# The layer norm of the first expert block moved into the last pair of the attention stage

### Which function is being tuned?

```python
h = W[x] + scale * (A[x] @ B)
h = h + attention(layernorm(h))      # 16 heads, causal
xf = layernorm(h)                    # eps 1e-5, over 256 features
scores = sigmoid(xf @ router_w.T)
topk_idx, w = route(scores, bias)    # 4 experts of 16
h = h + silu(xf @ sg.T) * (xf @ su.T) @ sd.T + routed(xf, topk_idx, w)
```

### Which lines change?

The buffers and semaphores of the second norm are made outside both stages. The statistics of block 0 are taken in the last pair of the attention, by VectorE between the masks of the last sequence and the norm of the attention of the one before; GpSimd's power comes after its last piece of weights, and ScalarE's norm after its last copy. The normed rows go into a buffer that holds the gathered rows of the embedding before (`emb_rows`, `a_rows`). In the expert stage the transposes of block 0 come first; the router's halves and the statistics of block 1 come behind the halves of `xT`, and TensorE's waits for the router and the constants move from ahead of block 0 to its first logits.

```diff
+def second_norm(h, keep, sem):
+    ln = {"h": h, "first_rows": keep("first_rows", [P, GT, ROW]), "minus_half": keep("minus_half2", [P, GT]),
...
+def ln_measure(nc, ln, g):
+    for t in range(GT):
+        last = nc.vector.bn_stats(ln["stats"][:, t, :], ln["h"][:, GT * g + t, :])
+    last.then_inc(ln["ln_step"], 1)
...
+def ln_average(nc, dve, ln, g):
+    dve.wait_ge(ln["ln_step"], 2 * g + 1)
+    need(dve, ln["rstd2_ready"], g)
+    for t in range(GT):
+        last = nc.vector.bn_aggr(ln["mean_var"][:, t, :], ln["stats"][:, t, :])
+    last.then_inc(ln["ln_step"], 1)
...
+def ln_spread(nc, dve, ln, g):
+    dve.wait_ge(ln["ln_step"], 2 * g + 2)
+    nc.vector.tensor_scalar(ln["minus_mean"][:], ln["mean_var"][:, :, 0], -1.0, None, ALU.mult)
+    nc.vector.tensor_scalar(ln["var_eps"][:], ln["mean_var"][:, :, 1], EPS, None, ALU.add
+                            ).then_inc(ln["eps2_added"], 1)
...
+def ln_root(nc, pool, ln, g):
+    pool.wait_ge(ln["eps2_added"], g + 1)
+    need(pool, ln["normed2"], g)
+    nc.gpsimd.tensor_tensor(ln["rstd"][:], ln["var_eps"][:], ln["minus_half"][:], ALU.pow).then_inc(ln["rooted"], 1)
+    pool.wait_ge(ln["rooted"], g + 1)
+    nc.gpsimd.tensor_tensor(ln["shift"][:], ln["minus_mean"][:], ln["rstd"][:], ALU.mult
+                            ).then_inc(ln["rstd2_ready"], 1)
...
+def ln_norm(nc, act, ln, g, rows):
+    act.wait_ge(ln["rstd2_ready"], g + 1)
+    for t in range(GT):
+        last = nc.scalar.activation(rows[:, t, 0:D], ln["h"][:, GT * g + t, :], ACT.Identity,
+                                    bias=ln["shift"][:, t:t + 1], scale=ln["rstd"][:, t:t + 1])
+    last.then_inc(ln["normed2"], 1)
...
-    emb_rows = sb("emb_rows", [P, 2, D])
-    a_rows = sb("a_rows", [P, 2, P])
+    flat_rows = ln["first_rows"][:].rearrange("p t r -> p (t r)")
+    emb_rows = flat_rows[:, 0:2 * D].rearrange("p (s d) -> p s d", s=2)
+    a_rows = flat_rows[:, 2 * D:2 * D + 2 * P].rearrange("p (s m) -> p s m", s=2)
...
# attention, GpSimd, at its end
+        nc.gpsimd.memset(ln["minus_half"][:], -0.5).then_inc(ln["half_set"], 1)
+        pool.wait_ge(ln["half_set"], 1)
+        ln_root(nc, pool, ln, 0)
...
# attention, VectorE, body
             if following:
                 low_q(i + 1)
                 low_k(i + 1)
+            else:
+                dve.wait_ge(added, SEQS - 2)
+                ln_measure(nc, ln, 0)
+                ln_average(nc, dve, ln, 0)
+                ln_spread(nc, dve, ln, 0)
 
             norm_attention(a)
...
# attention, ScalarE, body
             copy_turned(b, 2)
+            if not following:
+                ln_norm(nc, act, ln, 0, ln["first_rows"])
...
# expert stage, GpSimd
-        nc.gpsimd.memset(minus_half[:], -0.5).then_inc(consts_set, 1)
-        pool.wait_ge(consts_set, 1)
-        root(0)
...
# expert stage, TensorE
                 if p == 0:
+                    if g == 0:
+                        pe.wait_ge(cast, 1)
+                        pe.wait_ge(router_lo, 1)
+                        pe.wait_ge(consts_set, CONSTS)
                     logits(g, parity)
...
         turn_x(0, 0, 0)
         turn_x(0, 0, 1)
-        pe.wait_ge(cast, 1)
-        pe.wait_ge(router_lo, 1)
-        pe.wait_ge(consts_set, CONSTS)
...
# expert stage, VectorE
-        for g in range(2):
-            measure(g)
-            average(g)
-            spread(g)
-            if g == 0:
-                dve.wait_ge(const_in, 32)
-                dve.wait_ge(cast, 1)
-                tt(router_w[:, 1], router_raw, router_w[:, 0].bitcast(F32), ALU.subtract).then_inc(router_lo, 1)
-        dve.wait_ge(consts_set, CONSTS)
         low_x(0, 0, 0)
         low_x(0, 0, 1)
+        dve.wait_ge(const_in, 32)
+        dve.wait_ge(cast, 1)
+        tt(router_w[:, 1], router_raw, router_w[:, 0].bitcast(F32), ALU.subtract).then_inc(router_lo, 1)
+        ln_measure(nc, ln, 1)
+        ln_average(nc, dve, ln, 1)
+        ln_spread(nc, dve, ln, 1)
+        dve.wait_ge(consts_set, CONSTS)
...
# expert stage, ScalarE
-        norm(0)
+        high_x(0, 0, 0)
+        high_x(0, 0, 1)
         act.wait_ge(const_in, 32)
         nc.scalar.activation(router_w[:, 0], router_raw, ACT.Copy).then_inc(cast, 1)
-        high_x(0, 0, 0)
-        high_x(0, 0, 1)
```

More of the change, by code:

```diff
@@ L72 @@
 TABLE_STEPS = 13
-CONSTS = 37
+CONSTS = 36
 PASSES = ((0, 0), (0, 1), (1, 0))
@@ L108, in build @@
         ident = keep("ident", [P, P])
+        ln = second_norm(h, keep, lambda name: whole.enter_context(nc.semaphore(name)))
         with ExitStack() as ctx:
-            attention_block(nc, ctx, h, ffn_hi, ffn_lo, ident, idx_d, emb_d, lora_a_d, lora_b_d, attn_w_d, ffn_w_d,
+            attention_block(nc, ctx, h, ffn_hi, ffn_lo, ident, ln, idx_d, emb_d, lora_a_d, lora_b_d, attn_w_d, ffn_w_d,
                             ident_d, const_d)
         with ExitStack() as ctx:
-            expert_block(nc, ctx, h, ffn_hi, ffn_lo, ident, router_d, bias_d, out_d)
@@ L117, in attention_block @@
-def attention_block(nc, ctx, h, ffn_hi, ffn_lo, ident, idx_d, emb_d, lora_a_d, lora_b_d, attn_w_d, ffn_w_d,
+            expert_block(nc, ctx, h, ffn_hi, ffn_lo, ident, ln, router_d, bias_d, out_d)
+def second_norm(h, keep, sem):
+    ln = {"h": h, "first_rows": keep("first_rows", [P, GT, ROW]), "minus_half": keep("minus_half2", [P, GT]),
+          "stats": keep("stats2", [P, GT, 6]), "mean_var": keep("mean_var2", [P, GT, 2]),
+          "minus_mean": keep("minus_mean", [P, GT]), "var_eps": keep("var_eps2", [P, GT]),
+          "rstd": keep("rstd2", [P, GT]), "shift": keep("shift", [P, GT])}
+    for name in ("half_set", "ln_step", "eps2_added", "rooted", "rstd2_ready", "normed2"):
+        ln[name] = sem(name)
+    return ln
@@ L118, in attention_block @@
+def attention_block(nc, ctx, h, ffn_hi, ffn_lo, ident, ln, idx_d, emb_d, lora_a_d, lora_b_d, attn_w_d, ffn_w_d,
                     ident_d, const_d):
@@ L239, in _ @@
         nc.gpsimd.memset(xn[:, 0, :], 0.0).then_inc(zeros_set, 1)
-        nc.gpsimd.memset(a_rows[:], 0.0).then_inc(zeros_set, 1)
+        nc.gpsimd.memset(a_rows, 0.0).then_inc(zeros_set, 1)
         nc.gpsimd.memset(minus_half[:], -0.5).then_inc(zeros_set, 1)
@@ L749, in _, with expert_block @@
         body(PAIRS - 1, following=False, after=False)
-def expert_block(nc, ctx, h, ffn_hi, ffn_lo, ident, router_d, bias_d, out_d):
+def expert_block(nc, ctx, h, ffn_hi, ffn_lo, ident, ln, router_d, bias_d, out_d):
     def sb(name, shape, dt=F32):
@@ L773, in expert_block @@
     earlier = sb("earlier", [P, EG, EG])
-    minus_half = sb("minus_half2", [P, GT])
     ones = sb("ones", [P, P])
@@ L781, in expert_block @@
     region_step = sb("region_step", [1, 2, EG])
[L783 to L789, removed]
+    later_rows = sb("later_rows", [P, BUFS - 1, GT, ROW])
+    rows = [ln["first_rows"][:]] + [later_rows[:, b] for b in range(BUFS - 1)]
     labels = sb("labels", [P, BUFS, 2, GT, ROW - D])
@@ L848, in expert_block @@
                                                 sem("consts2_cast"))
-    router_lo, ln_step, eps_added, rooted = sem("router_lo"), sem("ln_step"), sem("eps2_added"), sem("rooted")
-    rstd_ready, normed, x_turned, x_hi, x_lo = (sem("rstd2_ready"), sem("normed2"), sem("x2_turned"), sem("x2_hi"),
-                                                sem("x2_lo"))
+    router_lo = sem("router_lo")
+    normed, x_turned, x_hi, x_lo = ln["normed2"], sem("x2_turned"), sem("x2_hi"), sem("x2_lo")
     logits_done, scored, score_turned, score_out = (sem("logits_done"), sem("scored"), sem("score_turned"),
@@ L916, in _ @@
     def _(pool):
[L917 to L922, removed]
         def number_rows(g):
@@ L936, in scatter @@
                 pool.wait_ge(first_in, GT * 16 * (g + 1))
-            nc.gpsimd.tensor_copy(rows[:, b, :, D:ROW], labels[:, b, k]).then_inc(labelled, 1)
+            nc.gpsimd.tensor_copy(rows[b][:, :, D:ROW], labels[:, b, k]).then_inc(labelled, 1)
             pool.wait_ge(labelled, 2 * g + k + 1)
@@ L940, in scatter @@
                 at = bass.IndirectOffsetOnAxis(ap=slot_int[:, b, k, t:t + 1], axis=0)
-                nc.gpsimd.indirect_dma_start(out=rows_d, out_offset=at, in_=rows[:, b, t, :],
+                nc.gpsimd.indirect_dma_start(out=rows_d, out_offset=at, in_=rows[b][:, t, :],
                                              in_offset=None).then_inc(scattered[b] if k else first_in, 16)
@@ L996, in _ @@
         nc.gpsimd.memset(count[:], 0.0).then_inc(consts_set, 1)
-        pool.wait_ge(consts_set, 8)
+        pool.wait_ge(consts_set, 7)
         for a in range(2):
@@ L1018, in _ @@
             if g < GROUPS - 1:
-                root(g + 1)
+                ln_root(nc, pool, ln, g + 1)
             if g == A_GROUPS + 1:
@@ L1046, in turn_x @@
             for t in range(GT):
-                mm = nc.tensor.transpose(misc_ps[:, t * P:(t + 1) * P], rows[:, g % BUFS, t, k * P:(k + 1) * P],
```

(9 more changed lines are left out.)

### What does the profiler show before the change?

One profiled execution on the slowest core, in us unless ns is written; L12 is line 12 of the kernel. 1 busy time (PEld: TensorE's weight loads), 2 busy tenths in 40 slices (PEclk: granted clock), 3 DMA queues, 4 the chain that ended last, 5 costly groups with the idle time before them and its releaser, 6 DMA issues.

```text
span 1457.7 us, 37596 instructions
## 1 busy us (share of the span) xinstructions
PE 1366.9 (94%) x11076; PEld 1148.5 (79%) x11076; DVE 1035.9 (71%) x4620; ACT 947.4 (65%) x3316; POOL 683.3 (47%) x830
## 2 busy tenths in 40 slices
PE   3899999999999999998699999999889999999997
PEld 2788888888888888886588888878767878887786
DVE  2699999999999999998477777787643444444443
ACT  1688888889888898888455555545334444444443
POOL 3223332233322332320245454455478888887787
PEclk9799999999999999999799999999989999999999
DMA  1010000110000010000022222222336666666565
GB/s 54 13 26 25 26 21 18 26 26 25 21 19 25 25 25 18 23 24 6 8 78 84 80 90 78 74 79 93 119 79 99 100 100 98 101 99 100 100 97 77
DMA packets 66867, 83.12 MB, mean 57 GB/s; under 512 B 10192, under 2 KB 59760, under 8 KB 66544
## 3 DMA queue, kind: packets, MB, share of 16 engines
q0 software_dynamic: 32384, 47.29, 17.3%
q1 hardware_dynamic: 34288, 33.43, 8.2%
HBM read 33.94 MB, written 46.74 MB: 55 GB/s over the span
## 4 chain that ended last, share of the span: by engine, by line
PE 32%; POOL 9%; DMA 4%; issue 4%; DVE 2%; ACT 1%; POOLq 0%; ACTq 0%; DVEq 0%
PE gate_ps L1088 6%; PE up_ps L1088 6%; PE out_ps L1100 6%; POOL out L984 6%; PE gate_ps L1148 5%; DMA out<-silu,xs 4%; PE out_ps L1172 3%; POOL hid L971 2%; PE misc_ps L1054 2%; PE misc_ps L1047 1%; PE up_ps L1161 1%; PE aux_ps L1070 1%; POOL expert_rows L941 0%; PE aux_ps L1134 0%; PE misc_ps L1134 0%
## 5 line engine op out<-in xcount | busy, mean ns | idle before, releaser
L659 ACT ACTIVATE probs<-probs,neg_max 128x128 f32<-128x128 f32 x1024 | 396.5, 391 | 23.7 <-DVE recip L484 15.2
L984 POOL DMA_INDIRECT out<-silu,xs x140 | 220.6, 1576 | 37.4 <-issue 22.1
L476 DVE CUSTOM_DVE_ANT_0 probs<-scores_ps,mask 128x128 f32<-128x128 f32 x1024 | 228.1, 281 | 11.4 <-issue 11.0
L1148 PE MATMUL gate_ps<-ffn_hi,xT 128*128 x560 | 212.2, 420 | 3.4 <-DVE xT L1425 3.4
L228 POOL TENSOR_TENSOR rstd<-var_eps,minus_half 128x2 f32<-128x2 f32 x32 | 23.2, 725 | 403.7 <-DVE var_eps L533 403.7
L659 ACT ACTIVATION_READ_ACCUMULATOR probs<-probs,neg_max 128x1 f32 x1024 | 194.4, 190 | 0.0
L344 PE MATMUL turn_ps<-ident,probs 128*128 128x128 f32 x1024 | 150.7, 281 | 9.2 <-ACT probs L659 6.7
L941 POOL DMA_INDIRECT expert_rows<-rows,slot_int x128 | 125.9, 984 | 39.5 <-issue 30.3
L344 PEld LDWEIGHTS turn_ps<-ident,probs 128*128 128x128 f32 x1024 | 114.7, 142 | 29.6 <-issue 25.4
L1536 ACT ACTIVATE silu<-gate_ps 128x256 f32<-128x256 f32 x140 | 54.0, 385 | 123.2 <-PE gate_ps L1148 123.2
L1432 DVE TENSOR_TENSOR hid<-gate_ps,silu 128x256 f32<-128x256 f32 x140 | 59.4, 424 | 104.0 <-ACT silu L1536 103.9
(11 more groups left out here) (196 smaller groups left out, 3640.4 us busy)
## 6 DMA issues: line engine op xcount, KB each, us to landing
xs<-expert_rows SPq DMA_DIRECT2D x140, 132.0 KB, 2.6
out<-h SPq DMA_DIRECT2D x16, 512.0 KB, 2.9
piece<-in_ffn_w SPq DMA_DIRECT2D x32, 144.0 KB
out<-silu,xs POOLq DMA_INDIRECT x140, 3.9
expert_rows<-rows,slot_int POOLq DMA_INDIRECT x128, 2.4
probs<-in_attn_w SPq DMA_DIRECT2D x1, 1024.0 KB, 5.2
emb_rows<-in_emb,idx_pair POOLq DMA_INDIRECT x64
a_rows<-in_lora_a,idx_pair POOLq DMA_INDIRECT x64
```

The lines of the kernel that those rows point to most:

```text
L476: last = nc.vector.tensor_tensor_reduce(probs[:, 4 * g + j, :], scores_ps[g][:, j * P:(j + 1) * P], mask[:], 1.0, NEVER, ALU.add, ALU.min, ...
L659: last = nc.scalar.activation(probs[:, j, :], probs[:, j, :], ACT.Exp, bias=neg_max[:, j:j + 1], scale=-1.0, accum_out=sums[:, j:j + 1])
L984: nc.gpsimd.indirect_dma_start(out=out_d, out_offset=at, in_=silu[:, t % 2, D:2 * D], in_offset=None, compute_op=ALU.add).then_inc(result_ ...
L1148: mm = nc.tensor.matmul(gate_ps[t % 2][:].rearrange("p (w n) -> p w n", w=2), xT[:, 0, a, k, at:at + P], both_w[b][:, :, k, bass.ds(column ...
```

### What were the times without the change?

| what | before |
| --- | --- |
| median of 3 runs | 1457.44 us |
| profiled execution, its time / its span | 1459.4 / 1457.7 us |
| busy: PE, DVE, ACT, POOL | 94%, 71%, 65%, 47% |
| last VectorE operation of the attention stage (`h`, L545) | 697.24 us, 0.42 us |
| GpSimd: power / shift of block 0 | 700.24 us, 1.01 us / 701.32 us, 0.20 us |
| ScalarE: norm of block 0 (4 operations) | 701.56 us, 2.07 us |
| granted clock 685:690, 690:711, 711:714, 714:720 us | 0.89, 0.50, 0.70, 1.00 |

### What was expected?

Between the stages the kernel was taken to be bound by a serial chain during which TensorE stands still. The terms 5.6 + 0.9 - 1.3 gave 5.2 us saved, hence 1452.3 us, range 1448 to 1456.5.

### Faster or slower?

The kernel needs nearly the same time, 0.43% less.

The changed kernel takes 1451.47 us in the median of 10 runs (1445.55 to 1453.04), against 1457.13 us of the kernel before in 10 runs (1453.09 to 1460.88): 5.66 us less, ratio 0.9957 with a 95% interval from 0.9942 to 0.9972. The profiled execution took 1452.8 us, with a span of 1451.1 us (before 1459.4 and 1457.7 us).

The account below looks back on a forecast made before the run.

Parts of the forecast that it names:

- the chain: Start of expert stage: block 0's statistics, power and norm run while TensorE stands still; taking them out saves about 5.6 us.
- 0.9 us behind the first transposes: Expert stage: second transposes wait for VectorE, busy with block 1's statistics; moving those back saves about 0.9 us.
- a loss of 1.3 us in the last pair: End of attention: added VectorE work of about 2.4 us delays a copy; part is taken up, 1.3 us lost.
- a shift of the start reaches the end: Expert stage: TensorE, busy 60.00 of 60 us between 740 and 800, holds it, so a shifted start reaches the end.
- The router's halves and the constants: Expert stage: they come before the logits need them, since their producers also start about 6 us earlier.
- The clock: TensorE's clock, granted at 0.50 at the transition, rises as long after the restart as in the kernel before.
- the 4 us that were held possible: TensorE's clock: if the shorter pause lets it rise sooner, up to 4 us more; needed for a result beyond 0.5%.
- The strongest way to slower: Last pair: longer wait drops the clock earlier, tail stretches 2.4 us or more, little regained; about 1465 us; slower 0.04.

Follow-up runs that it names:

- the held kernel: Changed kernel with TensorE's first transposes held until VectorE has taken 40 more statistics with unused results; 1466.2 us, ratio 1.0061 to the kernel before.
- the one with the statistics late: Changed kernel with block 0's statistics moved behind the reciprocal's copy of the last sequence, where VectorE waits for TensorE; 1451.52 us, ratio 0.9957 to the kernel before.

### Why was the prediction right, and where its terms were off?

The forecast was 1452.3 us, 5.2 us less than before, by a sum of 5.6 us for the chain, 0.9 us behind the first transposes, and a loss of 1.3 us in the last pair. The kernel takes 1451.47 us, 5.66 us less, inside the range of 1448 to 1456.5 us.

**The main cause of the outcome** is that the norm of block 0 (statistics on VectorE, the power on GpSimd, ScalarE's norm), which ran one after the other while TensorE stood idle, no longer stands between the last addition to `h` and the first transposes. Before, 6.45 us lay between the two, now 0.75 us: 5.70 us, forecast as about 5.6. With the whole norm put back and everything else left changed, the 6.44 us were there again and the kernel took 1459.16 us against 1453.82 us of the changed one in the same session. With ScalarE's 2.07 us alone put back, the first transposes came 2.1 us later. In the changed kernel this norm runs for 2.06 us from 690.18 us on, where ScalarE had nothing else to do, as forecast.

**That a shift of the start reaches the end** was argued from TensorE being busy throughout between 740 and 800 us. With the first transposes held 13.2 us longer the kernel took 1466.2 us, 14.7 us more than the changed one had in another session, and in all eight profiled executions 337.9 to 338.4 us lie between the first product of the shared expert's up projection (`up_ps`) and the last store of `h`.

**The 0.9 us behind the first transposes** were right in size (0.87 us), but I put them down to the order on VectorE alone, that is to moving the statistics of block 1 behind the remainder halves. That step missed. With only these statistics put back in front, the second transposes came 0.17 us later. Before, the statistics of block 1 stood behind the remainder half of the router's weights, which waited for ScalarE's rounding of the router, which waited behind ScalarE's norm; so they started at 704.39 us, after the first transposes. Once the norm is out of the stage they can start with it. Which of the two removes the delay depends on whether the other is there: either does most of it (with the whole norm put back but the order kept, the distance is 2.69 us). They don't add. The old order with the router's remainder ahead as well, and the norm out, was not run.

**The router's halves and the constants** were expected in time for the logits, because their producers start about 6 us earlier. They were in time: the router's remainder was ready at 704.28 us, the logits began at 705.52 us. The reason was wrong: ScalarE's rounding of the router started at 703.06 us instead of 703.54 us, 0.5 us earlier and not 6, for it now stands behind both halves of `xT`, and its load is issued at 698.74 us, when the stage begins (697.95 us before).

**The loss in the last pair** was mis-sized. I counted a delay of 2.4 us, of which 1.1 us are taken up by TensorE's wait for ScalarE. The delay of the next addition to `h` was 1.84 us (9.16 us instead of 7.32 us after the addition before it), since the work is only 2.0 us from its start to the copy behind it, with no gaps to speak of. 1.1 us were taken up as counted, and the last addition came 0.72 us later, not 1.3. Part of that is the clock: it fell at about the same time in both kernels, 688.9 and 689.1 us, but the delay put more of TensorE's turns (transposes) of the exponents behind its fall. The last eight turns took 1.67 us, where eight take 1.09 us at full speed; in the kernel before the last four took 0.96 us, where four take 0.63 us. The difference of the two losses, 0.25 us of the 0.72, is an estimate from these durations. Where the statistics were taken at a place where VectorE waits anyway, the copy behind them came 0.14 us after the product that it reads, against 0.07 us without them, so that place costs under 0.1 us by this reading.

**The clock** was expected to rise as long after TensorE's restart as before. That step missed too, by a little: it rose 7.4 us after the first transposes instead of 9.1 us, and the logits' products, four of which now start at the higher level and not two, bring 0.40 us, far from the 4 us that were held possible. What sets the rise stays open. It came 6.6 to 7.5 us after the first transposes in the four profiled executions with 0.75 us between the last addition to `h` and them, 8.5 us with 2.85 us between, 8.4 and 9.1 us with 6.4 us, and 9.3 us with 14.0 us. A longer pause goes with a later rise, but executions with the same pause differ by up to 0.9 us. The page "TensorE: Matmul & The Clock Gate" of the Trainium skill, section "What's actually happening", says that the gate watches how busy TensorE has been and that its window runs free of the kernel's start. By that rule the rise may move between executions at the same pause, and the 0.9 us agree with it; but those executions are of different kernels, and the two of the changed kernel have it 7.4 and 7.3 us after the first transposes, so the rule is not shown here.

The sum as measured by the cuts is 5.70 + 0.87 + 0.40 - 0.72 = 6.25 us, against 5.2 forecast; the medians say 5.66 us, and their interval (0.9942 to 0.9972, 4.1 to 8.5 us) holds both. The strongest way to slower, a pause in the last pair that costs more than it brings, did not come: the clock fell to 0.50 at about 689 us in both kernels, and the tail grew by 0.72 us.

### What carries over to other kernels?

Where a stage begins with a chain over three engines whose inputs have long been ready, take the chain into idle slots of the stage before: it costs what the slot delays there, and brings its whole length where the next stage is held by one engine throughout. When two causes hide one another (a busy VectorE that was itself held by the chain), put each back alone before giving either the credit. When runs scatter by more than the effect, cut the profiles at fixed operations and compare the pieces.

### What did the runs show of the hardware?

The profiled executions fall into two courses early on, in code that does the same work in all of them, and the granted clock goes with the courses. The two executions of the changed kernel are of the first course; the held kernel, which is the changed one up to the expert stage, is of the second. In one, its mean between 36 and 72 us is 0.72, in the other 0.81 to 0.86; here are windows of the changed kernel and of the one with the statistics late (the clock is the third column from the end):

```profile
36.00:72.00 36.00, 30.79 (x258) 25.94 (x257) 23.54 (x127) 24.06 (x106) 7.43 (x11) 0.72 0.05 13
```

```profile
36.00:72.00 36.00, 30.39 (x287) 25.65 (x287) 26.59 (x151) 27.25 (x119) 10.49 (x14) 0.86 0.08 19
```

In the same 36 us VectorE takes 127 operations in the one and 151 in the other. The addition to `h` of sequence 61 then starts at 679.6 to 680.1 us in the five executions of the first course and at 675.9 us in the three of the second: 4 us, nearly the size of the whole effect, in code that the experiments leave alone. The page "TensorE: Matmul & The Clock Gate" of the Trainium skill, section "What's actually happening", says that the gate's window runs free of the kernel's start. That could give such courses; the runs show only that course and clock go together.

A second part of the scatter comes from the tiles of the routed experts: from the last store of `h` to the end of the span it took 406.0 to 412.6 us, 406.0 and 409.2 us in two executions of the very same kernel. What sets that was not looked into.
